# Post-norm attention block with an expert layer: expert weights loaded one matrix per quad, the stored values laid out anew, and a SyncE queue that does not wait on landings

### What does this kernel compute?

```python
x = L0_attn_x
x = _layernorm(x + _L0_attn_ref(x, Wq, bq, Wk, bk, Wv, bv, Wo, bo))
x = _layernorm(x + _L0_ffn_ref(x, gate_w, w1, b1, w2, b2))
...
allowed = (j <= i) & (i - j < WINDOW)          # WINDOW = 32
scores = jnp.where(allowed, q k^T / sqrt(8), NEG_INF)
out = softmax(scores) @ v @ Wo + bo
...
top_w, top_idx = jax.lax.top_k(xf @ gate_w, 2)
combine = scatter(softmax(top_w))
h = gelu(einsum('td,edf->tef', xf, w1) + b1)   # D = 128, F = 512, E = 8
y = einsum('tef,efd->ted', h, w2) + b2
out = einsum('ted,te->td', y, combine)
```

### What was edited?

- Weights: the 16 matrices (w1 and w2 of 8 experts) are loaded one by one, each with a semaphore of its own, in the quads that `PIECE_QUAD` lists, and split at the steps in `SPLIT_STEP`, from step 10 to step 62 (before: every second step from 12 to 42). The small biases are loaded three quads earlier and prepared in three parts.
- Values: `vwin` is now laid out by parity, half of the heads, key and block. A store of half a quad is four transfers with rows of 72 words; a gather is still two, with one run of 8 blocks for each key (2304 bytes) where there were 8 rows of 288.
- SyncE: both stores of a quad come before the gather of the first half; the second half is gathered in the next turn of the loop, behind the next keys. The load of x waits for the value projection of two quads back instead of its output projection.
- Setup: for quad 0 ScalarE issues three of the six key transfers; copies of the masks move between GpSimd, ScalarE and VectorE, and the split of the output bias moves from before the first score maximum to after it.

```diff
@@ -32,7 +32,8 @@
 OC = 2 * VW
 BODY, FILL = 4, 3
 FIRST, LAST = -QT, TILES + 5
-SPLIT_FROM, SPLIT_EVERY = 3 * QT, 2
+PIECE_QUAD = [0, 1, 2, 3, 4, 5, 5, 6, 7, 8, 9, 9, 10, 11, 12, 13]
+SPLIT_STEP = [QT * q + 10 + 2 * (q in PIECE_QUAD[:k]) for k, q in enumerate(PIECE_QUAD)]
 BATCH_SIZES = [8] * 5 + [4] * 4 + [2] * 4
 URGENT, QUICK = 4, 6
 BATCH_START = [sum(BATCH_SIZES[:k]) for k in range(len(BATCH_SIZES))]
...
@@ -241,7 +242,7 @@
         pM = ctx.enter_context(nc.psum_tensor("pM", [P, 512], FP32))
         m_out = pM[:, 0:YW]
         m_rank = [pM[:, n:n + 8 * NE] for n in (256, 256 + 8 * NE)]
-        vwin = nc.dram_tensor("vwin", (2, WINDOW + QS, 2 * VC), FP32, kind="Internal").ap()
+        vwin = nc.dram_tensor("vwin", (2, 2, WINDOW, 1 + QT * NJ, VC), FP32, kind="Internal").ap()
         xs = nc.dram_tensor("xs", (NE * REGION + NT, ROW), FP32, kind="Internal").ap()
         zs = nc.dram_tensor("zs", (TOPK * TOKENS, D), FP32, kind="Internal").ap()
 
...
@@ -391,7 +393,7 @@
         def _(sp):
             def load_x(g):
                 if 0 <= g < QUADS:
-                    reach(sp, proj_full, QT * (g - 2))
+                    reach(sp, v_full, 2 * (g - 2))
                     sp.dma_start(xT[:, g % 3, :], xT_in_dram[:, g * QS:(g + 1) * QS]).then_inc(xT_in[g % 3], 16)
                     sp.dma_start(Y[:, g * QT:(g + 1) * QT, 0:D], xt_dram[:, g * QT:(g + 1) * QT, :]).then_inc(y_in[g % 3], 16)
 
...
@@ -416,7 +418,7 @@
                     sp.wait_ge(km_zero[g % 2], 1)
                     reach(sp, scores_full, 2 * QT * (g - 1))
                     for part, have in enumerate((0, 0, 1)):
-                        for l in range(GL):
+                        for l in range(1 if g == 0 else GL):
                             r = MR + part * GL * HD + l * HD
                             sp.dma_start(KM[r:r + HD, g % 2, l, :, WINDOW:],
                                          k_nat[l * GH * HD:(l + 1) * GH * HD, g % 2, have, :]).then_inc(km_in[g % 2], 16)
...
@@ -431,50 +433,57 @@
 
             def spread_v(g, h):
                 if 0 <= g < QUADS:
-                    p, r = g % 2, WINDOW + h * QS // 2
+                    p = g % 2
                     reach(sp, v_done, 2 * g + h + 1)
                     for n in range(2):
                         reach(sp, vb_in[p][n], 32 * (g // 2))
-                    sp.dma_start(vwin[p, r:r + QS // 2, :].rearrange("(n t) c -> t n c", n=QT // 2),
-                                 v_nat[:, p, h * QT // 2:(h + 1) * QT // 2, :]).then_inc(vwin_out[p][h], 16)
+                    for n in range(h * QT // 2, (h + 1) * QT // 2):
+                        for b in range(2):
+                            sp.dma_start(vwin[p, b, :, 1 + n * NJ:1 + (n + 1) * NJ, :].rearrange("k j c -> j k c"),
+                                         v_nat[:, p, n, b * VC:(b + 1) * VC]).then_inc(vwin_out[p][h], 16)
 
             def gather_v(g, h):
                 if 0 <= g < QUADS:
-                    p, m, r = g % 2, h * QT * NJ // 2, h * QS // 2
-                    reach(sp, vwin_out[p][h], 16 * (g // 2 + 1))
+                    p, many = g % 2, QT * NJ // 2
+                    reach(sp, vwin_out[p][h], 64 * (g // 2 + 1))
                     reach(sp, pv_full, 2 * QT * (g - 1))
                     for b in range(2):
-                        sp.dma_start(VB[64 * b:64 * b + 64, p, b, m:m + QT * NJ // 2, :],
-                                     view(vwin[p, r:r + 2 * WINDOW, b * VC:(b + 1) * VC], [[WINDOW * 2 * VC, QT * NJ // 2], [1, VC]])).then_inc(vb_in[p][h], 16)
+                        first = vwin[p, b, :, h * many:(h + 1) * many, :]
+                        keys = bass.AP(tensor=first.tensor, offset=first.offset, ap=[[VC, 2], [(1 + QT * NJ) * VC, WINDOW], [1, many * VC]])
+                        sp.dma_start(VB[64 * b:64 * b + 64, p, b, h * many:(h + 1) * many, :], keys).then_inc(vb_in[p][h], 16)
 
             sp.wait_ge(zeroed, ZEROED)
             for p in range(2):
-                sp.dma_start(vwin[p, 0:WINDOW, :], padrow[0:WINDOW, :, :].rearrange("t n c -> t (n c)")[:, 0:2 * VC]).then_inc(vpad_out, 16)
+                sp.dma_start(vwin[p, :, :, 0, :].rearrange("b k c -> k b c"), padrow[0:WINDOW, :, 0:VC]).then_inc(vpad_out, 16)
             spread_k(0)
             spread_q(0)
             load_x(1)
             sp.wait_ge(vpad_out, 32)
             sp.wait_ge(vb_zero, 1)
-            for h in range(2):
-                spread_v(0, h)
-                gather_v(0, h)
+            spread_v(0, 0)
+            spread_v(0, 1)
+            gather_v(0, 0)
+            gather_v(0, 1)
             for g in range(QUADS):
                 spread_k(g + 1)
+                if g:
+                    gather_v(g, 1)
                 load_x(g + 2)
                 spread_q(g + 1)
-                for h in range(2):
-                    spread_v(g + 1, h)
-                    gather_v(g + 1, h)
-                if g == 5:
+                spread_v(g + 1, 0)
+                spread_v(g + 1, 1)
+                gather_v(g + 1, 0)
+                for k, quad in enumerate(PIECE_QUAD):
+                    if quad == g:
+                        e, n = k // 2, k % 2
+                        sp.dma_start(wall_words[:, e, n * F:(n + 1) * F], (w1, w2)[n][:, e, :]).then_inc(w_in[k], 16)
+                if g == 2:
                     sp.dma_start(b1_all, b1).then_inc(b1_in, 16)
                     sp.wait_ge(b2_zero, 2)
                     for row in (0, 32):
                         sp.dma_start(b2raw[row:row + 1, :, :], b2.rearrange("(a e) d -> a e d", a=1)).then_inc(b2_in, 16)
+                if g == 3:
                     sp.dma_start(xs[NE * REGION:NE * REGION + NT, :].rearrange("(n p) c -> p n c", p=P), padrow[:, :, :]).then_inc(tail_out, 16)
-                if 1 <= g <= NE // 2:
-                    e = 2 * (g - 1)
-                    for n, w in enumerate((w1, w2)):
-                        sp.dma_start(wall_words[:, e:e + 2, n * F:(n + 1) * F], w[:, e:e + 2, :]).then_inc(w_in[g - 1], 16)
 
             sp.wait_ge(pad_done, 1)
             for e in range(0, NE, 2):
...
@@ -617,11 +626,16 @@
             for w in (Wk[:, :], kb[:, :], Wq[:, :], qb[:, :]):
                 nc.scalar.mul(w, w, UP).then_inc(proj_scaled, 1)
             act.wait_ge(kmask_in, 16)
-            nc.scalar.copy(*mask_heads(0, H // 2, H)).then_inc(masks_even, 1)
-
-            def hot_even():
-                act.wait_ge(qhot_in, 16)
-                nc.scalar.copy(*hot_groups(0, 1, GH)).then_inc(masks_even, 1)
+            nc.scalar.copy(*mask_heads(0, H - 4, H)).then_inc(masks_even, 1)
+
+            def spread_k_upper(g):
+                if 0 <= g < QUADS:
+                    act.wait_ge(k_split, g + 1)
+                    act.wait_ge(km_zero[g % 2], 1)
+                    reach(act, scores_full, 2 * QT * (g - 1))
+                    for part, have in enumerate((0, 0, 1)):
+                        r = MR + part * GL * HD + HD
+                        act.dma_start(KM[r:r + HD, g % 2, 1, :, WINDOW:], k_nat[GH * HD:, g % 2, have, :]).then_inc(km_in[g % 2], 16)
 
             def split_of(s):
                 g, part = s // QT + 1, s % QT
...
@@ -671,11 +685,11 @@
                     nc.scalar.activation(E[:, t % 2, a * 512:(a + 1) * 512], pS[:, a, :], ACT.Exp, scale=SCORE_SCALE).then_inc(exp_done, 1)
 
             def split_high(s):
-                k, rest = divmod(s - SPLIT_FROM, SPLIT_EVERY)
-                if rest == 0 and 0 <= k < 2 * NE:
+                if s in SPLIT_STEP:
+                    k = SPLIT_STEP.index(s)
                     e, n = k // 2, k % 2
                     up = w_up32[:, k % 2, :]
-                    act.wait_ge(w_in[e // 2], 32)
+                    act.wait_ge(w_in[k], 16)
                     reach(act, w_lo, k - 1)
                     nc.scalar.mul(up, wall_words[:, e, n * F:(n + 1) * F], WUP).then_inc(w_up, 1)
                     reach(act, w_up, k + 1)
...
@@ -954,10 +971,15 @@
                 if s == FIRST + 1:
                     tables()
                     centre()
-                if s == FIRST + 3:
+                if s == FIRST:
+                    dve.wait_ge(qhot_in, 16)
+                    nc.vector.tensor_copy(*hot_groups(0, 1, GH)).then_inc(masks_even, 1)
+                if s == FIRST + 2:
+                    nc.vector.tensor_copy(*mask_heads(1, 0, H // 2)).then_inc(masks_odd, 1)
+                if s == 0:
                     bias_parts()
-                if s == 32:
-                    biases()
+                if s in (31, 34, 39):
+                    biases((31, 34, 39).index(s))
 
 
             made = [0]
...
```

More of the change, by code:

```diff
@@ L253, in build @@
         masks_odd = sem("masks_odd")
+        masks_odd_pool = sem("masks_odd_pool")
         xT_in = [sem(f"xT_in_{n}") for n in range(3)]
@@ L305, in build @@
         pos_done = sem("pos_done")
-        w_in = [sem(f"w_in_{n}") for n in range(NE // 2)]
+        w_in = [sem(f"w_in_{n}") for n in range(2 * NE)]
```

(34 more changed lines are left out.)

### Where does the old version spend its time?

One profiled execution on the slowest core, in us unless ns is written; L12 is line 12 of the kernel. 1 busy time (PEld: TensorE's weight loads), 2 busy tenths in 40 slices (PEclk: granted clock), 3 DMA queues, 4 the chain that ended last, 5 costly groups with the idle time before them and its releaser, 6 DMA issues.

```text
span 682.8 us, 26335 instructions
## 1 busy us (share of the span) xinstructions
PE 576.9 (84%) x10193; PEld 424.8 (62%) x10193; DVE 477.0 (70%) x1459; ACT 396.1 (58%) x919; POOL 351.9 (52%) x366
## 2 busy tenths in 40 slices
PE   3799798689789998999886079999999999992995
PEld 1466455456455655666554069999999999991331
DVE  4555475576566866877677659888888888871675
ACT  6355465466456764556533157777777777661565
POOL 9600103433333534457656607676666766874664
PEclk9999999889889998999988579999999999997998
DMA  4765776885676566767631468788788888743685
GB/s 100 112 125 114 164 165 163 134 186 107 129 138 119 144 128 135 135 148 170 141 82 42 154 216 275 259 284 278 261 278 274 269 281 275 261 156 124 191 265 160
DMA packets 125825, 121.90 MB, mean 179 GB/s; under 512 B 45873, under 2 KB 104308, under 8 KB 125702
## 3 DMA queue, kind: packets, MB, share of 16 engines
q1 hardware_dynamic: 115814, 102.48, 57.3%
q0 software_dynamic: 8640, 17.06, 8.5%
q10 hardware_dynamic: 1248, 0.68, 0.4%
HBM read 40.68 MB, written 28.12 MB: 101 GB/s over the span
## 4 chain that ended last, share of the span: by engine, by line
PE 52%; issue 13%; SPq 13%; DMA 10%; POOL 6%; DVE 4%; ACT 2%; POOLq 0%; ACTq 0%; DVEq 0%
PE pT L1120 10%; PE pO L1138 6%; PE pS L1110 6%; PE pO L1229 5%; SPq L497 4%; PE pS L1126 4%; PE pT L1215 3%; PE pC L1066 3%; PE pS L1215 3%; PE pC L1076 3%; SPq L500 3%; SPq L493 2%; POOL zs L595 2%; DMA E<-xs 2%; PE pM L1149 2%
## 5 line engine op out<-in xcount | busy, mean ns | idle before, releaser
L574 POOL DMA_INDIRECT xs<-Y,pos x128 | 124.1, 970 | 137.0 <-PE pS L1110 105.8
L595 POOL DMA_INDIRECT zs<-E,dst x142 | 150.9, 1063 | 81.6 <-DVE dst L1022 35.0
L665 ACT COPY PT<-pT 128x512 f32<-128x512 f32 x128 | 74.9, 586 | 110.1 <-PE pT L1120 108.7
L1229 PE MATMUL pO<-area 128*128 128x128 f16 x1704 | 110.6, 219 | 0.0
L814 DVE TENSOR_REDUCE nmax<-pS 128x8 bf16<-128x512 f32 x128 | 87.6, 685 | 28.5 <-PE pS L1110 28.2
L1229 PEld LDWEIGHTS pO<-area 128*128 128x128 f16 x1704 | 101.1, 98 | 0.8
L1120 PE MATMUL pT<-ident,E 128*128 128x128 f32 x512 | 90.2, 303 | 0.0
L1017 DVE SCALAR_TENSOR_TENSOR area<-VB,area 128x1024 f16<-128x1024 f32 x71 | 87.1, 1226 | 2.4
L1138 PEld LDWEIGHTS pO<-VB,PT 128*32 128x32 f32 x4096 | 47.4, 115 | 57.3 <-issue 54.3
L671 ACT ACTIVATE E<-pS 128x512 f32<-128x512 f32 x128 | 76.9, 602 | 9.5 <-PE pS L1126 9.5
L1110 PE MATMUL pS<-area,Q 112*32 112x128 f16 x2048 | 57.0, 233 | 28.5 <-issue 25.2
(11 more groups left out here) (181 smaller groups left out, 1056.5 us busy)
## 6 DMA issues: line engine op xcount, KB each, us to landing
area<-wall SPq DMA_DIRECT2D x71, 546.0 KB
E<-xs SPq DMA_DIRECT2D x71, 132.0 KB, 3.1
VB<-vwin SPq DMA_DIRECT2D x64, 144.0 KB, 3.1
area<-zs SPq DMA_DIRECT2D x16, 512.0 KB, 4.5
area<-k_nat SPq DMA_DIRECT2D x96, 64.0 KB
Q<-q_nat SPq DMA_DIRECT2D x48, 128.0 KB
vwin<-v_nat SPq DMA_DIRECT2D x32, 144.0 KB, 3.7
xT<-xT_in_dram SPq DMA_DIRECT2D x16, 256.0 KB, 6.7
```

The lines of the kernel that those rows point to most:

```text
L574: nc.gpsimd.indirect_dma_start(xs, bass.IndirectOffsetOnAxis(ap=pos[:, c, t:t + 1], axis=0), Y[:, t, 0:ROW], None).then_inc(rows_out[t % B ...
L595: nc.gpsimd.indirect_dma_start(zs, bass.IndirectOffsetOnAxis(ap=dst[:, u, n:n + 1], axis=0), zrow[:, v, n, :], None, bounds_check=TOPK * T ...
L1229: last = nc.tensor.matmul(o, hp[:, v, c, n * P:(n + 1) * P], wts2[:, part, c, :], start=False, stop=(c == FC - 1 and part == 0 and hp is Hl))
```

### How long did it take before?

| | before |
|---|---|
| time, median of 3 runs | 690.2 us (687.35 to 690.22) |
| profiled execution, its own time | 684.59 us |
| its span in the trace | 682.8 us |
| TensorE matmul busy | 576.9 us, 84% |
| TensorE weight load busy | 424.8 us, 62% |
| VectorE busy | 477.0 us, 70% |
| ScalarE busy | 396.1 us, 58% |
| GpSimd busy | 351.9 us, 52% |
| hardware DMA queue q1 | 115814 packets, 102.48 MB, 57.3% of 16 engines |
| mean granted TensorE clock | 0.93 of full speed |

### What happened to the run time?

Slower: a run takes 16.0% more time than it did.

The changed kernel takes 790.2 us (median of 10 runs, 784.32 to 793.77) where the kernel before takes 683.32 us in the same comparison (674.56 to 690.22): a ratio of 1.160, with a 95% interval of 1.154 to 1.165. It was forecast to gain 25 us and lost 107. The profiled execution has a span of 791.9 us. The executions profiled for two of the experiments (the old buffer put back, the weight schedule alone) were disturbed, 1.7 and 1.8% longer than the fastest of the same kernel, and nothing is read from their traces.

A forecast was written before the change was run, and what follows sets the result against it. The prediction took TensorE's waits for keys or queries that SyncE sent late to bound attention. Early quads 20 us, later waits 4 and setup 1 gave 690 - 25 = 665 us, range 650 to 681.

The forecast's parts named there:

- the six early quads: Attention quads from 64.03 to 205.85, in which the weights arrive: falling to the later quads' pace saves 20 us.
- the waits of the later ones: Later attention quads hold some of TensorE's 14 waits at first scores: 4 us saved, less the moved weight splits' cost.
- the setup: Before attention: the shorter setup was put at 1 us saved, an estimate.
- The unfavourable case: Value stores: eight a quad with 288-byte rows make SyncE 1.5 us later every quad, about 710 us; slower had chance 0.06.
- SyncE's stops: Attention: SyncE stands still 129.1 us in 32 waits between storing and gathering values, so keys or queries go out late.
- The hole that the forecast showed as its example: TensorE's chain in attention: one 4.70 us hole at 126.85, shown as a wait caused by SyncE's stops.
- The clock: Attention matmuls: granted clock 0.83 in 120 to 140 against 1.00 in 40 to 60; fewer holes should shorten them.

### Why was the prediction wrong?

**The main cause.** The new layout gave the gather of the values a source whose outermost dimension is 2, and the gathers had only about two packets under way at once: 3,500 packets of 2304 bytes went through at 33 GB/s. A gather of the chain took about 10 us to land where the median before was 3.1, TensorE waited 116.4 us for gathers in 25 waits, and the time rose from 683 to 790 us. Cutting each gather into two with an outermost size of 32, with layout, rows and bytes unchanged, brought 7.39 packets at once, 108 GB/s and 675.3 us; putting the old layout back brought 685.8 us, and the new layout alone in the old kernel took 879.0 us.

**The step that failed.** The prediction's sum had terms for the six early quads (20 us), the waits of the later ones (4) and the setup (1), and none for the gather of the values: it let the gather land as fast as before. It counted stores, issues and bytes per row, and on those the new gather looks better, since one run of 2304 bytes replaces eight rows of 288. The written order of the dimensions, `[[VC, 2], [..., 32], [1, 576]]` in place of 64 rows of keys, was not read as a statement on how many packets the transfer has under way. The unfavourable case that it did name (eight narrow stores a quad, 710 us) looked at the right object, the layout, and at the wrong transfer: with the gathers widened and all the narrow stores kept the kernel took 675 us. The sum also started from 690 us, the median of three runs; in the comparison the kernel before took 683.

**SyncE's stops.** The forecast held that SyncE is late because it stands still between storing the values and gathering them. That was borne out as to the stops and wrong as to their price. With the order, the setup and the biases changed, and buffer and weights as before, SyncE's waits for the stores fell from 129.1 to 24.5 us and TensorE's waits at the scores from 25.2 to 15.7 us:

```profile
SPq L439 <- ACT Y L656: 52.6, 18, 5.5
SPq L422 <- DVE k_nat L855: 45.1, 16, 5.2
...
SPq L448 <- DMA vwin<-v_nat: 24.5, 14, 3.1
```

```profile
PE pS L1129 <- issue: 15.7, 17, 2.2
```

That gave 0.8% (3 to 8 us of 681), where 25 were forecast for it and the weights together. Seventeen short waits at the scores are left. In that run SyncE waits 52.6 us for values (L439) and 45.1 us for keys (L422) that are not made yet: a queue that is ahead still cannot send them sooner.

The hole that the forecast showed as its example, 4.70 us at 126.85, is not plainly a stop of the queue either. In the chain of the kernel before it stands right behind a transfer of keys that took 8.78 us to land:

```profile
118.07 8.78 DMA area<-k_nat
126.85 4.70 issue
```

SyncE had issued these keys right behind two weight loads of 512 KB each:

```profile
113.44 1.13 SPq L477 DMA_DIRECT2D wall<-w  x2
114.68 4.00 SPq L421 DMA_DIRECT2D area<-k_nat  x6
120.45 1.89 SPq L430 DMA_DIRECT2D Q<-q_nat  x3
```

So keys and queries had all been issued by 122.3 us, and TensorE stood until 131.55; what it still waited for after the keys the profile does not name. That the weights held the transfers up is likely, not shown.

**The weights.** The forecast let the first six quads, in which the weights arrive, fall to the pace of the later ones, for 20 us. It took the early quads' slowness for the weights' doing and the later quads' pace for what is left without them. Each part alone is a little faster: the kernel before with the new weight schedule alone took 676.2 us (ratio 0.994), and the changed kernel with the old buffer and the old weight schedule 675.2 (ratio 0.992), both against 681.4. Both together, with the old buffer, took 685.8 us against 686.9, a ratio of 0.998 (0.992 to 1.004): they add up neither to their own sum nor to what was forecast. Why they do not is open. It would fit that each takes out the same holes: in the executions profiled, the new order with the setup left TensorE 4.7 us of unnamed waits at the scores in the first six quads, with all the weights still there, where the kernel before had 18.9. No run here shows it.

**The clock.** The forecast let fewer holes bring a higher clock. The link between holes and clock held, with the sign turned: with more holes the mean granted clock fell from 0.93 to 0.87, and the same matmuls were busy 18 us longer.

### What carries over to other kernels?

A new DRAM layout is to be judged by its access patterns, outermost size first: a transfer with fewer and longer rows can be slower if the dimension that is written first is small. When a kernel gets slower while its DMA engines get idler, look for a transfer with few packets under way at once, and cut it so that a large dimension comes first, before anything is concluded on order or bandwidth. Stops of an issuing queue need not be worth their sum: 105 us of them removed here, together with a changed setup, gave 3 to 8 us. And a hole behind a late transfer can be one of landing and not of issue: look at what was issued just ahead of it.

### What did the runs show of the hardware?

- The 2304-byte gather from an outermost size of 2 had 1.86 packets under way at once and at most 4, at 33 GB/s; from an outermost size of 32, 7.39 and at most 19, at 108 GB/s. A single packet took 0.132 us in the first and 0.158 us in the second, so each packet took a little longer and the rate more than tripled.
- With the mean DMA share at 0.44 and 0.48 in two windows from 120 to 160 us the changed kernel was bound by its gathers all the same (116.4 us of TensorE's waits): the share is a mean over 16 engines and does not show that a transfer with two packets under way is the path.
- The store of half a quad, in transfers with an outermost size of 4, never had more than 8 packets under way, and the gather with 2 never more than 4.
